# Adjacency lists in a four-layer graph kernel: a search for ones in place of key products and maxima, and the list arithmetic moved one layer earlier

## The edit

- ACT's conversion of a row tile of `adj` to bf16 also adds up its row (`accum_out`), so each row's count of ones is in `rdeg`.
- DVE makes a needle of eight numbers from the count, ones for the first `rdeg` places and zeros for the rest, and `max_index` finds their places in the bf16 row. The key products on POOL and DVE, the MAX8 and the two rows of keys are gone.
- The 16 searches lie at other places: 10 in the stage that turns the tiles (as before), 2 after the first two one-hot tiles of layer 0, 3 between layers 0 and 1, 1 after the second group of layer 1. Before, the last 6 lay between layers 0 and 1.
- `lists` takes row and tile numbers from the found places by bit operations; a compare of 128 x 2048 and a reduction (`G16`, `hi8`) are gone.
- `lists`, `positions` and the permutation move from layer 2's first product into layer 1, between its groups; `prefix` runs on PE after tile 10 of layer 1, with one more copy by ACT; `permuted` follows tile 4 of layer 2's first product, not tile 13, and the turning of the lists tile 9.
- After layer 2's first product, `high_rows`, `within_lists` and `picks` all lie ahead of the first group of the second product; before, `picks` lay behind it.

```diff
-EARLY_LISTS = 10
-OWN_KEYS = 6
+FOUND_FIRST = 10
+PREFIX = 10
+FOUND_SECOND = 12
+FOUND_THIRD = 15
...
                                         col.unsqueeze(2).to_broadcast([P, 4, P]), ALU.mult).then_inc(diag_ready, 1)
-            nc.gpsimd.iota(key0[:, :], [[1, N]], base=1, channel_multiplier=0, allow_small_or_imprecise_dtypes=True).then_inc(keys_ready, 1)
             nc.gpsimd.iota(thr[:, :], [[P, T]], base=1, channel_multiplier=0, allow_small_or_imprecise_dtypes=True).then_inc(keys_ready, 1)
             nc.gpsimd.iota(trow[:, :], [[1, T]], base=0, channel_multiplier=0, allow_small_or_imprecise_dtypes=True).then_inc(keys_ready, 1)
             nc.gpsimd.iota(hrow[:, :], [[1, T]], base=1, channel_multiplier=0, allow_small_or_imprecise_dtypes=True).then_inc(keys_ready, 1)
             nc.gpsimd.iota(pidx[:, :], [[0, 1]], base=0, channel_multiplier=1, allow_small_or_imprecise_dtypes=True).then_inc(keys_ready, 1)
+            nc.gpsimd.iota(krow[:, :], [[1, KM]], base=0, channel_multiplier=0, allow_small_or_imprecise_dtypes=True).then_inc(keys_ready, 1)
             for k in range(KM):
                 nc.gpsimd.memset(lim[:, k:k + 1], float(P * sum(c > k for c in KCAP))).then_inc(keys_ready, 1)
+            nc.gpsimd.affine_select(out=tri2[:, :], in_=onesb[:, :], compare_op=ALU.is_ge, fill=0.0, base=0,
+                                    pattern=[[1, P]], channel_multiplier=-1).then_inc(tri_ready, 1)
             rstd_of(0)
-            def keys(it, ring, key):
-                pool.wait_ge(a_ready, it + 1)
-                if it >= 2:
-                    pool.wait_ge(top_ready, it - 1)
-                nc.gpsimd.tensor_tensor(ring[it % 2][:, :], A[:, it, :], key[:, :], ALU.mult).then_inc(m_ready, 1)
-            pool.wait_ge(keys_ready, 5 + KM)
-            pool.wait_ge(hT_ready, 4)
-            for it in range(OWN_KEYS):
-                keys(it, M0, key0)
             pool.wait_ge(logits_ready, 1)
...
             rstd_of(1)
             pool.wait_ge(h_ready, 2 * NG)
-            nc.gpsimd.iota(key1[:, :], [[1, N]], base=1, channel_multiplier=0, allow_small_or_imprecise_dtypes=True).then_inc(keys_ready, 1)
-            pool.wait_ge(keys_ready, 5 + KM + 1)
-            for it in range(EARLY_LISTS, T):
-                keys(it, M1, key1)
             for q in range(NG - 1):
...
             pool.wait_ge(h_ready, 3 * NG)
             even_tile(4, T + 1)
-            pool.wait_ge(proj_ready, T)
-            nc.gpsimd.affine_select(out=tri2[:, :], in_=onesb[:, :], compare_op=ALU.is_ge, fill=0.0, base=0,
-                                    pattern=[[1, P]], channel_multiplier=-1).then_inc(tri_ready, 1)
             for t in range(6, T, 2):
...
                 act.wait_ge(a_loaded[it % 4], 16 * (it // 4) + 16)
-                nc.scalar.copy(A[:, it, :], a32[it % 4][:, :]).then_inc(a_ready, 1)
+                nc.scalar.activation(A[:, it, :], a32[it % 4][:, :], ACT.Copy,
+                                     accum_out=rdeg[:, it:it + 1]).then_inc(a_ready, 1)
...
                     if t == 2 * GT - 1:
                         turned(0)
+                    if t == PREFIX:
+                        act.wait_ge(prefix_bank, 1)
+                        nc.scalar.copy(CN[:, :], bank[6][:, 0:T * KS + KS]).then_inc(cn_copied, 1)
                     if t == 3 * GT - 1:
...
                 return last
+            def prefix():
+                pe.wait_ge(tri_ready, 1)
+                pe.wait_ge(ind_ready, 1)
+                flat = I9[:, :, :].rearrange("p i k -> p (i k)")
+                ranks9 = bank[6][:, 0:T * KS].rearrange("p (i k) -> p i k", k=KS)
+                nc.tensor.matmul(bank[6][:, 0:T * KS], tri2[:, :], flat, start=True, stop=False)
+                for it in range(T - 1):
+                    nc.tensor.matmul(ranks9[:, it + 1:T, :], onesb[:, :],
+                                     I9[:, it:it + 1, :].to_broadcast([P, T - 1 - it, KS]), start=False, stop=False)
+                nc.tensor.matmul(bank[6][:, 0:T * KS], zeros[:, :], flat, start=False, stop=True)
+                for it in range(T):
+                    last = nc.tensor.matmul(bank[6][:, T * KS:T * KS + KS], onesb[:, :], I9[:, it, :], start=it == 0, stop=it == T - 1)
+                last.then_inc(prefix_bank, 1)
             def first_product(turn, project):
...
                     if t == 2 * GT - 1:
                         turn(0)
+                    if t == PREFIX:
+                        prefix()
                     if t == 3 * GT - 1:
...
             tile_waits(1, 1)
             wide_part(pcs2, 1, 1, 0, EARLY)
-            def prefix():
-                pe.wait_ge(tri_ready, 1)
-                pe.wait_ge(ind_ready, 1)
-                flat = I9[:, :, :].rearrange("p i k -> p (i k)")
-                ranks9 = bank[4][:, 0:T * KS].rearrange("p (i k) -> p i k", k=KS)
-                nc.tensor.matmul(bank[4][:, 0:T * KS], tri2[:, :], flat, start=True, stop=False)
-                for it in range(T - 1):
-                    nc.tensor.matmul(ranks9[:, it + 1:T, :], onesb[:, :],
-                                     I9[:, it:it + 1, :].to_broadcast([P, T - 1 - it, KS]), start=False, stop=False)
-                nc.tensor.matmul(bank[4][:, 0:T * KS], zeros[:, :], flat, start=False, stop=True).then_inc(prefix_bank, 1)
-                for it in range(T):
-                    last = nc.tensor.matmul(bank[5][:, 0:KS], onesb[:, :], I9[:, it, :], start=it == 0, stop=it == T - 1)
-                last.then_inc(prefix_bank, 1)
             def permuted():
+                pe.wait_ge(proj_ready, T)
                 pe.wait_ge(perm_ready, 1)
                 for it in range(T):
                     last = nc.tensor.matmul(bank[7][:, 0:2 * PAIRS], Q[:, it, :], W[:, it, :, :].rearrange("p c k -> p (c k)"),
                                             start=it == 0, stop=it == T - 1)
                 last.then_inc(perm_bank, 1)
-            wide_rest(pcs2, 1, 3, between={6: prefix, 13: permuted})
+            def turned_lists():
+                pe.wait_ge(lh_ready, 1)
+                nc.tensor.transpose(bank[5][0:PAIRS, 0:P], LH[:, :, 0], ident[:, :]).then_inc(lo_bank, 1)
+            wide_rest(pcs2, 1, 3, between={4: permuted, 9: turned_lists})
...
             pe.wait_ge(proj_ready, T)
             pe.wait_ge(w3_ready, 1)
-            pe.wait_ge(lh_ready, 1)
-            nc.tensor.transpose(bank[5][0:PAIRS, 0:P], LH[:, :, 0], ident[:, :]).then_inc(lo_bank, 1)
             wide_rest(pcs1, 2, 3, turn_group(3, 2), project3)
...
             then(nc.vector.tensor_reduce(spread[:, H:H + 1], spread[:, 0:H], AX_X, ALU.max))
             then(nc.vector.tensor_scalar(spread[:, H:H + 1], spread[:, H:H + 1], 60.0, None, ALU.is_gt))
-            def keys(it, ring, key):
+            def neighbours(it):
                 dve.wait_ge(a_ready, it + 1)
-                then(nc.vector.tensor_tensor(ring[it % 2][:, :], A[:, it, :], key[:, :], ALU.mult))
-            def neighbours(it, ring):
-                nc.vector.max(out=top8[:, it, :], in_=ring[it % 2][:, :]).then_inc(top_ready, 1)
+                then(nc.vector.tensor_scalar(needle[it % 2][:, :], krow[:, :], rdeg[:, it:it + 1], None, ALU.is_lt))
+                nc.vector.max_index(out=near[:, it, :], in_max=needle[it % 2][:, :],
+                                    in_values=A[:, it, :]).then_inc(near_ready, 1)
+            dve.wait_ge(keys_ready, 5 + KM)
             for it in range(6, T):
                 first_half(it)
-                if it - 6 < OWN_KEYS:
-                    dve.wait_ge(m_ready, it - 6 + 1)
-                else:
-                    dve.wait_ge(top_ready, it - 6 - 1)
-                    keys(it - 6, M0, key0)
-                neighbours(it - 6, M0)
+                if it - 6 < FOUND_FIRST:
+                    neighbours(it - 6)
...
             one_hot(0, 0)
             one_hot(1, 1)
+            for it in range(FOUND_FIRST, FOUND_SECOND):
+                neighbours(it)
             choose(dve, 0, *counted(by_slots, over_all))
...
             split(h1[:, group(NG - 1), :], pcs, NG - 1, rest)
-            for it in range(EARLY_LISTS, T):
-                dve.wait_ge(m_ready, OWN_KEYS + it - EARLY_LISTS + 1)
-                neighbours(it, M1)
+            for it in range(FOUND_SECOND, FOUND_THIRD):
+                neighbours(it)
             def layer1(q):
                 dve.wait_ge(mm_copied, GT * q + GT + 2)
                 gq = group(q)
                 dg = accs[q % 2][:, :, 3 * D:PC].rearrange("p t o -> p (t o)")
-                then(nc.vector.tensor_copy(cdeg[:, gq], dg))
                 then(nc.vector.tensor_scalar(inv[:, gq], dg, 0.0, None, ALU.is_equal))
...
                 split_wide(ys[:, group(q), 2 * D:3 * D], pcs2, q)
-            for q in range(NG - 1):
-                layer1(q)
-            first_pieces(0)
-            layer1(NG - 1)
-            for q in range(NG - 2, NG):
-                first_pieces(q)
             def lists():
```

(91 more changed lines are left out.)

## What the kernel has to compute

```python
x = jax.random.normal(..., (2048, 128))
adj = jax.random.bernoulli(..., 0.000976562, (2048, 2048)).astype(jnp.float32)
...
h = relu(layernorm(x)); x = x + L0(h, adj, weight, att_weight)   # attention over the neighbours, 4 heads
h = relu(layernorm(x)); x = x + L1(h, adj)                       # (adj.T @ h) / adj.sum(axis=0)
h = relu(layernorm(x)); x = x + L2(h, adj, W)                    # T1 = adj@h; T2 = 2*adj@T1 - h; sum of T_k @ W[k].T
h = relu(layernorm(x)); x = x + L3(h, adj, W, a)                 # below
...
def L3(X, A, W, a):
    XW = X @ W
    s_col, s_row = XW @ a[0, :f], XW @ a[0, f:]
    den = jnp.exp(leaky_relu(s_row[:, None] + s_col[None, :], 0.01))
    num = A @ den
    att = jnp.where(num != 0, den / jnp.where(num != 0, num, 1.0), 0.0)
    return A @ (att @ XW)
```

## The kernel as it stood

| what | value |
|---|---|
| time, median of 3 runs | 599.41 us (596.18 to 604.35) |
| the profiled execution's own time | 602.81 us |
| its span | 601.1 us |
| busy: PE, DVE, ACT, POOL | 438.6, 450.2, 241.7, 171.6 us |
| chain that ended last, by engine | PE 43%, DVE 39%, issue 8%, POOL 5%, ACT 3% |
| POOL key products (L577), 12 | 49.0 us busy, 4111 ns each; 4% of the chain |
| DVE MAX8 (L1607), 16 | 36.6 us busy, 2292 ns each; 2% of the chain |
| mean granted clock of PE | 0.841 |

### Its profile

One profiled execution on the slowest core, in us unless ns is written; L12 is line 12 of the kernel. 1 busy time (PEld: TensorE's weight loads), 2 busy tenths in 40 slices (PEclk: granted clock), 3 DMA queues, 4 the chain that ended last, 5 costly groups with the idle time before them and its releaser, 6 DMA issues.

```text
span 601.1 us, 10109 instructions
## 1 busy us (share of the span) xinstructions
PE 438.6 (73%) x3981; PEld 397.3 (66%) x3981; DVE 450.2 (75%) x857; ACT 241.7 (40%) x321; POOL 171.6 (29%) x123
## 2 busy tenths in 40 slices
PE   0687526799999997349799787851598776445996
PEld 0677516799999864125489687731597776445996
DVE  2878885989999868674659968537879999996111
ACT  2579600121111411002555276330244858664563
POOL 2346992001010027810236344213551000000151
PEclk9996557898989868759979799875698978776999
DMA  7788003343334000000000030006540000000011
GB/s 282 312 315 305 17 3 111 114 149 109 105 105 130 28 1 0 0 1 1 0 1 2 2 119 2 0 3 210 177 141 2 0 2 1 0 0 1 1 36 35
DMA packets 13025, 42.39 MB, mean 71 GB/s; under 512 B 1263, under 2 KB 4271, under 8 KB 10799
## 3 DMA queue, kind: packets, MB, share of 16 engines
q1 hardware_dynamic: 9839, 33.28, 15.5%
q0 software_dynamic: 2160, 7.87, 4.3%
q10 hardware_dynamic: 976, 0.59, 0.4%
HBM read 32.24 MB, written 9.48 MB: 69 GB/s over the span
## 4 chain that ended last, share of the span: by engine, by line
PE 43%; DVE 39%; issue 8%; POOL 5%; ACT 3%; DMA 1%; ACTq 0%; DVEq 0%; POOLq 0%
PE bank L1222 10%; PE bank L1160 9%; PE bank L1179 6%; DVE Fl L2025 5%; DVE Fl L2036 5%; PE bank L1195 4%; DVE Fl L2028 4%; POOL M L577 4%; PE bank L1412 3%; PE bank L1162 3%; DVE Fl L2021 2%; PE bank L1402 2%; DVE top L1607 2%; DMA a3B<-in_L_gnn_a 1%; DVE stats L1465 1%
## 5 line engine op out<-in xcount | busy, mean ns | idle before, releaser
L1222 PE MATMUL bank<-pcs,Ar 128*128 128x256 f32 x768 | 99.3, 291 | 7.2 <-DVEq L1497 5.3
L1222 PEld LDWEIGHTS bank<-pcs,Ar 128*128 128x128 f32 x768 | 96.1, 198 | 9.9 <-DVEq L1497 5.9
L646 POOL CAST Ar<-AT 128x2048 fp32r<-128x2048 bf16 x24 | 51.2, 2142 | 171.9 <-PE bank L1222 158.6
L1402 PE MATMUL bank<-ident,Fl 128*128 128x128 f32 x240 | 44.0, 318 | 51.8 <-DVE Fl L2036 51.8
L1160 PE MATMUL bank<-whp,G 128*128 128x136 bf16 x768 | 69.4, 237 | 9.2 <-DVE G L1722 5.2
L1412 PE MATMUL bank<-XW,aT 128*128 128x128 f32 x480 | 72.4, 302 | 0.6
L1402 PEld LDWEIGHTS bank<-ident,Fl 128*128 128x128 f32 x240 | 34.5, 168 | 54.0 <-DVE Fl L2036 54.0
L1412 PEld LDWEIGHTS bank<-XW,aT 128*128 128x128 f32 x480 | 67.0, 217 | 2.0 <-issue 1.7
L1160 PEld LDWEIGHTS bank<-whp,G 128*128 128x128 bf16 x768 | 60.6, 106 | 9.9 <-issue 5.7
L1739 DVE SCALAR_TENSOR_TENSOR zc<-rows,wc,ATc 128x128 f32<-128x128 f32 (+1 forms) x192 | 53.5, 349 | 11.0 <-ACT ATc L827 7.6
L1162 PE MATMUL bank<-AT,G 128*128 (+1 forms) x256 | 59.3, 232 | 0.0
(11 more groups left out here) (255 smaller groups left out, 753.6 us busy)
## 6 DMA issues: line engine op xcount, KB each, us to landing
a<-in_adj SPq DMA_DIRECT2D x16, 1024.0 KB, 6.7
at_rows<-AT SPq DMA_DIRECT2D x16, 512.0 KB, 4.4
rows<-tau SPq DMA_DIRECT2D x16, 256.0 KB, 3.6
OH<-lo_rows SPq DMA_DIRECT2D x1, 1728.0 KB, 7.1
out<-X SPq DMA_DIRECT2D x4, 256.0 KB, 2.2
AT<-at_rows,idx POOLq DMA_INDIRECT x15, 5.1
W<-in_L_gnn_W ACTq DMA_DIRECT2D x1, 192.0 KB, 6.3
attB<-in_L_gnn_att_weight ACTq DMA_DIRECT2D x1, 128.0 KB, 5.0
```

The costliest lines, as they stand in the source:

```text
L646: nc.gpsimd.tensor_copy(Ar[t % 4][:, :, :], AT[:, :, t * P:t * P + P]).then_inc(ar_even, 1)
L1222: last = nc.tensor.matmul(bank[WIDE[number][t % 3]][:, 0:2 * D], Ar[t % 4][:, kt, :], pieces[:, kt, :], start=kt == 0, stop=kt == T - 1)
L1402: last = nc.tensor.transpose(bank[c][:, P * k:P * k + P], Fl[n % 3][:, BANK * c + P * k:BANK * c + P * k + P], ident[:, :])
```

## Expected

The prediction took DVE's program order to bound the kernel where the change acts, with PE waiting; 5 + 16 - 2 + 7 = 26 us, less 1 us for the clock, gave about 574 us, between 563 and 588.

## Measured

New time over old: 0.9415, so faster.

| | before | after |
|---|---|---|
| time, median (lowest to highest) | 601.62 us (596.18 to 604.35) | 565.68 us (563.67 to 568.05) |
| profiled execution, its span | 602.81 us, 601.1 us | 566.98 us, 565.2 us |
| mean granted clock of PE | 0.841 | 0.866 |

Both medians are of four runs; the three of the kernel before in the table further up are among its four. The ratio after to before is 0.9415, 95% interval 0.9329 to 0.95: 5.9% faster, 35.9 us. The time lies in the predicted range, near its lower end; the predicted gain was 25 us (26, less 1 for the clock).

What follows compares the result with a forecast made beforehand.

Steps and rivals of the forecast that it cites:

- The search reads a row once: In DVE's searches: like MAX8, each reads its row once, an estimated 2.3 us.
- The strongest way to the other side: In DVE's 16 searches: about two passes per row, 37 us more on DVE, some 30 on the path, near 604 us.
- Some 5 us in the turning stage: While tiles are turned: the stage's last search ends some 5 us before 86.7 us.
- The predicted tile of 3.4 us: In the turning stage: search of 2.3 us and needle of some 0.2 us, about 3.4 us per tile on DVE.
- 16 us between layers 0 and 1: Before layer 1's first group: it can begin near 236 us, PE's 18.23 us stop shrinks to about 2, 16 us gained.
- 2 us of loss for what is put elsewhere: Moved 2 and 1 searches and shorter list arithmetic: mostly in DVE's waits for PE, 2 us of loss allowed.
- 7 us in layer 2: In layer 2: lists, positions and PE's 4.42 us stop leave the first product, 5 us; picks no longer separating groups, 2 us.
- 2 us for the picks: In layer 2's second product: picks no longer separates two groups, 2 us gained, an estimate without a row.
- 1 us less for a lower granted clock from denser work: On PE: denser work at a lower granted clock takes 1 us off the gain.

## Review

### Why the prediction was right, and why its sum was 11 us short

The prediction gave 574 us, 25 us less than before, and named the right cause; two terms of its sum were too small. The main cause of the gain is that the key products are gone, the products of each row tile of `adj` with a row of column numbers, on POOL and DVE. With all 16 of them left out of the kernel before, and nothing else changed but the waits for them (its lists then hold wrong columns), it took 571.45 us against 601.21: 29.8 us, where the whole change brought 35.9. As ratios to the time before these are 0.9464 and 0.9415, with intervals that overlap. By the stretches of the traces, which leave out when an execution reached its first tiles, the products were worth 26.6 us, 11.5 while the tiles are turned and 15.05 between layers 0 and 1. Leaving out only the six products between the layers brought 16.2 us.

**The search reads a row once: right.** The strongest way to the other side was a search of two passes. FIND_INDEX8 took 2.285 us for 2048 values, MAX8 2.292, both 36.6 us for 16. The Trainium skill, "Vector Engine (DVE) Microarchitecture Reference", section 3.9, describes the search as a load of eight needles and then a stream over the row; the trace agrees, with 0.09 us for the load.

**Some 5 us in the turning stage: right,** 6.2. The predicted tile of 3.4 us is the mean: the ten searches start 3.42 us apart (48.53 to 79.34 us). One costs 3.2 us, and 4.1 where its needle meets an instruction of POOL. Without products the stage took 32.7 us, and after the change 38.0; the needles and their loads give the 5.3 us between them, 0.33 us for most and 1.22 for two.

**16 us between layers 0 and 1: the mechanism right, the size too small; 20.8.** The prediction counted DVE's waits for POOL's products, and let PE's stop of 18.23 us before the first group of layer 1 shrink to 2. It shrank to 3.82 us, 14.4 less; the other 6.4 us came ahead of it, because PE's product before the stop ended 16.5 us after layer 0's last shift and not 22.9. What the prediction left out is what the products did to the split that feeds this product: its subtraction and its cast took 4.42 and 4.16 us, against 0.69 and 0.43 after the change. With two products put back on POOL, and DVE waiting for them only much later, both came back at 4.42 and 4.16 us, layer 1's first group came 7.46 us later, and the time was 571.74 us. That leaves 7.6 of the 15.05 us for waits. The remaining 5.8 us (17.73 us for this stretch without products in the old order, 11.97 us after the change) are three searches fewer in this place, less the needles of the other three. With all six searches put here the kernel took 568.16 us (0.9489 of the time before), so the places matter little.

**2 us of loss for what is put elsewhere: too small by the marks, 3.6.** Layer 1 took 1.4 us more, with lists and positions in it. Layer 0 took 2.2 us more, but I can't put that down to the two searches in it: over eight traces layer 0 took 130.3 to 133.0 us, with these searches (132.2 to 133.0) and without (130.3 to 133.0).

**7 us in layer 2: too small; 12.4.** The prediction counted PE's one stop of 4.42 us before the permutation, and 2 us for the picks, for which it had no row. With the new, shorter list arithmetic put back into layer 2, the layer took 89.0 us, between the 93.1 of before and the 80.7 of the change: 4.1 us less than before, and 8.3 for the move, of which layer 1 pays 3.2 back. The 4.1 are not all the arithmetic's: with the old arithmetic and the products left out the layer took 91.5 and 91.8 us. With the list arithmetic put back the whole kernel took 568.69 us; by the ratios to before, 0.9468 and 0.9415, the move is worth 3.2 us of the 35.9, with intervals that overlap. The windows view shows what the one stop misses. Its columns are start to end, length, busy us of PE, PEld, DVE, ACT and POOL with their counts, granted clock, DMA share, GB/s; the first row is the stop between layers 0 and 1, the others are layer 2, before the change

```profile
255.00:263.50 8.50, 0.02 (x1) 0.03 (x1) 6.69 (x25) 0.00 (x0) 1.01 (x1) 0.50 0.00 0
...
308.90:346.10 37.20, 32.76 (x287) 31.92 (x285) 33.46 (x47) 18.34 (x24) 18.85 (x9) 0.91 0.00 1
346.10:365.90 19.80, 16.01 (x130) 15.61 (x130) 13.04 (x30) 14.85 (x16) 7.27 (x5) 1.00 0.24 91
365.90:402.00 36.10, 29.22 (x185) 24.42 (x185) 22.90 (x58) 15.05 (x29) 9.63 (x6) 0.87 0.00 0
```

and after the change

```profile
285.60:315.30 29.70, 29.15 (x257) 28.63 (x256) 21.67 (x26) 18.38 (x25) 15.71 (x8) 1.00 0.15 61
315.30:334.40 19.10, 15.57 (x129) 15.17 (x127) 13.19 (x27) 14.27 (x16) 6.95 (x6) 1.00 0.00 1
334.40:366.40 32.00, 27.12 (x185) 23.04 (x185) 20.89 (x57) 15.52 (x29) 9.20 (x6) 0.93 0.00 1
```

PE stood idle for 15.1 us of layer 2 before and 9.0 after: half of the 12.4. The other half is busy time, 78.0 us before and 71.8 after. Of that 1.2 us are the matmuls that count for the permutation, which now run in layer 1; some 5 us less for the same products go with the higher granted clock.

**1 us less for a lower granted clock from denser work: the wrong way.** No run shows this term. The mean clock rose from 0.841 to 0.866, and in layer 2 from 0.91, 1.00 and 0.87 to 1.00, 1.00 and 0.93. It was lowest where PE stood still: 0.50, the lower of TensorE's two levels (1.2 of 2.4 GHz), in the 8.50 us of its longest stop in which it was busy for 0.02 us. The first product of layer 2, which after the change hardly stops, has the full clock.

**Still open.** That the turning stage's 11.5 us are the products is shown by the run without any; how they split there into waits for POOL, DVE's own four products and slowed instructions was read from the trace and not tried alone. What layer 0's spread comes from was not tried either, and the clock was not tried apart from the stops.

### What to carry to other kernels

When a helper engine is taken off the path, look not only for the waits that name it: look in the same rows for instructions of the other engine that take several times what they take elsewhere, and count those too. To see what a part was worth, take it out of the old kernel; putting it back into the new one can add a new collision, as the needles did. And add up stretches between marks that both kernels have, because an execution's start alone moved the marks by up to 6 us.

### What the runs showed of the hardware

- **DVE is held beside POOL, by the kind of its instruction, not by its size.** A needle of 128x8, 0.21 us alone, took 4.01 us beside a product of POOL's, and 1.10 us beside POOL's shorter instructions; a subtraction of 128x512 took 4.42 us and not 0.69. MAX8 and FIND_INDEX8 took 2.28 to 2.30 us in the same places. POOL's two products began at 217.69 us and took 8.64 us together, and DVE's two slow instructions ended at 222.42 and 226.62 us, each about when one product did. The Trainium skill, "SBUF — State Buffer", section "Who interferes with whom", says that DVE instructions with two inputs in SBUF contend with POOL instructions that read SBUF, that copies, casts and scalar operations in their two-port modes contend for a pair of ports shared with POOL, held for a whole instruction, and that instructions with one input outside these modes don't contend. These rows agree; in which mode an instruction ran they don't show.
- **ACT's count is nearly free.** The conversion took 1.93 us after the change against 1.92 before, with 0.21 us for reading the sum behind it. The turning stage after the change is 5.3 us longer than without products, and DVE's needles and loads in it are 5.3 us, so the count cost nothing that shows there.
- **The start of an execution varies.** The copy of turned tile 6 began between 44.2 and 50.1 us in eight traces, while the turning stage after it took 44.20 us in both traces of the old stage and 37.99 to 38.01 us in all five of the new one.
